# Node passes beside the gathers, node rows made at the edges and scattered: a two-part graph network on one core

## The edit

The program is laid out anew around the same sums. In a layer, 49 steps (`SLOTS`) each take four edge columns and two node units. A node unit gives every node the row that it has without incoming edges and stores it. At the edges, h[dst] (gathered anyway) is passed on and the running sum of the messages added, so the last edge of each run holds the finished node row; it is normalized and kept in SBUF (`arena`), and after the layer's node rows are stored, all 196 columns are scattered over them (`layer_pool`); columns that end no run go to spare rows of their own. The ranks of the sort stand behind the layer loop. In the second part the first hop makes x1 = layernorm(x + ...) at the gathered rows from a table that holds h2 and x side by side (512 + 512 bytes), projects it to 131 columns and scatters those; the nodes' own x1 is made in both hops, and half of the last phase (`half_args`, `half_join`) beside the second; the last phase has the other half. Loops are written out in full, and the scatters no longer have a bounds check.

The programs of the engines:

```diff
-edge_pool(pool, e0)
+layer_pool(pool, 0)
 sort_pool(pool, low_pass, by_low)
 sort_load(pool, low_pass, by_low)
-pool.wait_ge(s_whole, 1)
-edge_pool(pool, e1)
+layer_pool(pool, 1)
 sort_pool(pool, high_pass, by_src)
 sort_load(pool, high_pass, by_src)
-pool.wait_ge(s_whole, 2)
-pool.wait_ge(s_zero2, 16 * 2 * ZDMAS)
-edge_pool(pool, e2)
-pool.wait_ge(s_whole, 3)
-edge_pool(pool, e3)
-dense_pool(pool, d3)
+pool.wait_ge(s_idx, 3)
+pool.wait_ge(s_copyx, 16 * (N // 2000))
+hop_pool(pool, 0)
+hop_pool(pool, 1)
...
-edge_tensor(pe, e0)
-pe.wait_ge(s_late, 1)
-dense_tensor(pe, d1)
-edge_tensor(pe, e1)
-dense_tensor(pe, d2)
+layer_tensor(pe, 0)
+sort_tensor(pe, low_pass)
+part_tensor(pe, 0, by_dst_set, D)
+pe.wait_ge(part_summed, 1)
+layer_tensor(pe, 1)
+sort_tensor(pe, high_pass)
+part_tensor(pe, 1, by_dst_set, D)
 prep_tensor(pe, by_src_set, 1)
-edge_tensor(pe, e2)
-edge_tensor(pe, e3)
-dense_tensor(pe, d3)
+hop1_tensor(pe)
+part_tensor(pe, 2, by_src_set, H1W)
+hop2_tensor(pe)
+part_tensor(pe, 3, by_src_set, H2W)
...
-edge_vector(dve, e0)
-dense_vector(dve, d1)
+layer_vector(dve, 0)
+node_rows_out(dve, 0)
+sort_vector(dve, low_pass, 0, True)
+ends_vector(dve, 0)
+layer_vector(dve, 1)
+node_rows_out(dve, 1)
+sort_vector(dve, high_pass, 8, False)
+ends_vector(dve, 1)
...
+hop1_vector(dve)
+hop_end_vector(dve, 0, H1W)
+hop2_vector(dve)
+hop_end_vector(dve, 1, H2W)
+last_vector(dve)
```

Tables and the new functions:

```diff
-msg_sum = dram("msg_sum", [TR, W])
-hop1 = dram("hop1", [TR, W])
-hop2 = dram("hop2", [TR, W])
-n1_table = dram("n1_table", [N, D])
-x1_table = dram("x1_table", [N, D])
+h1 = dram("h1", [TR, D])
+h2x = dram("h2x", [TR, 2 * D])
+x1a = dram("x1a", [N, D // 2])
+x1b = dram("x1b", [N, D // 2])
+outa = dram("outa", [N, D // 2])
+hop1 = dram("hop1", [TR, H1W])
+hop2 = dram("hop2", [TR, H2W])
...
+SLOTS = T // QUAD
...
+arena = sb("arena", [P, T, D], of=kept)
...
 def turn_quad(pe, bank, tile):
     for j in range(QUAD):
         last = pe.transpose(quad(bank)[:, j, :], tile[:, j, 0:D], ident[:, :])
     return last
+def mix_quad(pe, bank, k, tile, w):
+    pe.matmul(ps[:, bank, :], ones_b[0:3, :], b3[:, k, :, :], start=True, stop=False, skip_group_check=True)
+    for j in range(QUAD):
+        last = pe.matmul(quad(bank)[:, j, :], tile[:, j * P:(j + 1) * P], w, start=False,
+                         stop=(j == QUAD - 1), skip_group_check=True)
+    return last
...
+def layer_pool(pool, l):
+    table = (x, h1)[l]
+    target = (h1, h2x.rearrange("n (a c) -> (n a) c", a=2))[l]
+    index, windex = ((by_dst_set.sca, by_dst_set.widx), (sca2, widx2))[l]
+    for s in range(SLOTS):
+        S = l * SLOTS + s
+        if S >= RING:
+            pool.wait_ge(turned, 2 * (S - RING) + 2)
+        for g in range(2):
+            for j in range(QUAD):
+                t = s * QUAD + j
+                pool.indirect_dma_start(
+                    got[:, S % RING, g, j, :], None, table[0:N, :],
+                    bass.IndirectOffsetOnAxis(ap=by_dst_set.gat[:, g, t:t + 1], axis=0))\
+                    .then_inc(gat[S % RING], 16)
+    for r in range(RING):
+        pool.wait_ge(rows_out[r], 16 * uses((l + 1) * UNITS, r, RING))
+    pool.wait_ge(s_zero, 32)
+    for s in range(SLOTS):
+        pool.wait_ge(row_normed, l * SLOTS + s + 1)
+        for t in range(s * QUAD, (s + 1) * QUAD):
+            pool.indirect_dma_start(target, bass.IndirectOffsetOnAxis(ap=index[:, t:t + 1], axis=0),
+                                    arena[:, t, :], None).then_inc(scattered, 16)
+    pool.wait_ge(part_summed, l + 1)
+    for b in range(2):
+        pool.indirect_dma_start(target, bass.IndirectOffsetOnAxis(ap=windex[:, b:b + 1], axis=0),
+                                merged[:, b, 0:D], None).then_inc(part_done, 16)
+    pool.wait_ge(part_done, 32 * (l + 1))
+def layer_sync(sp, l):
+    source, width = ((x, D), (h1, D))[l]
+    target = (h1, h2x)[l]
+    def load(u):
+        U = l * UNITS + u
+        if U >= RING:
+            sp.wait_ge(unit_turned, U - RING + 1)
+        sp.dma_start(xin[:, U % RING, :, :], node_rows(source, unit_base(u))).then_inc(rows_in[U % RING], 16)
+    def store(u):
+        U = l * UNITS + u
+        sp.wait_ge(unit_normed, U + 1)
+        if u == UNITS - 1:
+            sp.wait_ge(rows_out[(U - 1) % RING], ring_dma(U - 1))
+        sp.dma_start(target[unit_base(u):unit_base(u) + ROWS, 0:D].rearrange("(p j) c -> p j c", j=QUAD),
+                     res[:, U % RING, :, :]).then_inc(rows_out[U % RING], 16)
+    for u in range(UNITS + 6):
+        if u < UNITS:
+            load(u)
+        if u >= 6:
+            store(u - 6)
+def layer_tensor(pe, l):
+    for s in range(SLOTS + 1):
+        S, U = l * SLOTS + s, l * UNITS + 2 * s
+        if s < SLOTS:
+            pe.wait_ge(gat[S % RING], slot_in(S))
+            for g in range(2):
+                if S >= 1:
+                    pe.wait_ge(copied, 2 * (S - 1) + g + 1)
+                turn_quad(pe, g, got[:, S % RING, g]).then_inc(turned, 1)
+            unit_turns(pe, U)
+        if s >= 1:
+            pe.wait_ge(clipped, S)
+            if S >= 2:
+                pe.wait_ge(chained, QUAD * (S - 1))
+            mix_quad(pe, 3, l, mT[:, (S - 1) % 2, :], ww[:, 7 * l + 5, :]).then_inc(messages, 1)
+            if S >= 2:
+                pe.wait_ge(arrived, S - 1)
+            mix_quad(pe, 4, 2 + l, gT[:, (S - 1) % 2, 1, :], ww[:, 7 * l + 3, :]).then_inc(passed, 1)
+        if s < SLOTS:
+            unit_mixes(pe, l, U)
+            unit_turns(pe, U + 1)
+            pe.wait_ge(copied, 2 * S + 2)
+            if S >= 1:
+                pe.wait_ge(clipped, S)
+            for g in range(2):
+                last = pe.matmul(ps[:, 2, :], ww[:, 7 * l + g, :], gT[:, S % 2, g, :], start=(g == 0),
+                                 stop=(g == 1))
+            last.then_inc(hidden, 1)
+            unit_mixes(pe, l, U + 1)
+def unit_turns(pe, U):
+    pe.wait_ge(rows_in[U % RING], ring_dma(U))
+    if U >= 1:
+        pe.wait_ge(unit_copied, U)
+    turn_quad(pe, 5, xin[:, U % RING]).then_inc(unit_turned, 1)
+def unit_mixes(pe, l, U):
+    pe.wait_ge(unit_copied, U + 1)
+    if U >= 2:
+        pe.wait_ge(unit_normed, U - 1)
+    mix_quad(pe, 6 + U % 2, 2 + l, xT[:, U % 2, :], ww[:, 7 * l + 3, :]).then_inc(unit_mixed, 1)
+def layer_scalar(act, l):
+    def unit_copy(U):
+        act.wait_ge(unit_turned, U + 1)
+        if U >= 2:
+            act.wait_ge(unit_mixed, U - 1)
+        act.activation(xT[:, U % 2, :], ps[:, 5, :], ACT.Copy).then_inc(unit_copied, 1)
+    def unit_root(U):
+        act.wait_ge(unit_stats, U + 1)
+        act.activation(nsd[:, U % 2, :], each_row(nst[:, U % 2], 2), ACT.Sqrt, bias=eps[:, 0:1],
+                       scale=1.0 / D).then_inc(unit_sd, 1)
+    def unit_norm(U):
+        act.wait_ge(unit_scale, U + 1)
+        if U >= RING:
+            act.wait_ge(rows_out[U % RING], ring_dma(U - RING))
+        for j in range(QUAD):
+            last = act.activation(res[:, U % RING, j, :], quad(6 + U % 2)[:, j, :], ACT.Identity,
+                                  bias=nsh[:, U % 2, j:j + 1], scale=nrs[:, U % 2, j:j + 1])
+        last.then_inc(unit_normed, 1)
+    for s in range(SLOTS + 2):
+        S, U = l * SLOTS + s, l * UNITS + 2 * s
+        if s < SLOTS:
+            for g in range(2):
+                act.wait_ge(turned, 2 * S + g + 1)
+                if S >= 2:
+                    act.wait_ge(hidden, S - 1)
+                    if g == 1:
+                        act.wait_ge(passed, S - 1)
+                act.activation(gT[:, S % 2, g, :], ps[:, g, :], ACT.Copy).then_inc(copied, 1)
+        if 1 <= s <= SLOTS:
+            unit_root(U - 1)
+        if 2 <= s:
+            act.wait_ge(row_stats, S - 1)
+            act.activation(esd[:, s - 2, :], each_row(est[:, s - 2], 2), ACT.Sqrt, bias=eps[:, 0:1],
+                           scale=1.0 / D).then_inc(row_sd, 1)
+        if s < SLOTS:
+            unit_copy(U)
+        if 1 <= s <= SLOTS:
+            unit_norm(U - 2)
+        if s < SLOTS:
+            unit_copy(U + 1)
+            act.wait_ge(hidden, S + 1)
+            if S >= 2:
+                act.wait_ge(messages, S - 1)
+            act.activation(mT[:, S % 2, :], ps[:, 2, :], ACT.Relu, bias=hbias[:, l:l + 1]).then_inc(clipped, 1)
+        if 1 <= s <= SLOTS:
+            unit_norm(U - 1)
+        if s < SLOTS:
+            unit_root(U)
+        if s >= 2:
+            act.wait_ge(row_scale, S - 1)
+            for j in range(QUAD):
+                row = arena[:, (s - 2) * QUAD + j, :]
+                last = act.activation(row, row, ACT.Identity, bias=esh[:, S % 2, j:j + 1],
+                                      scale=ers[:, S % 2, j:j + 1])
+            last.then_inc(row_normed, 1)
+def layer_vector(dve, l):
+    def unit_stat(U):
+        dve.wait_ge(unit_mixed, U + 1)
+        pair_stats(dve, nst[:, U % 2], quad(6 + U % 2)).then_inc(unit_stats, 1)
+    def unit_scales(U):
+        dve.wait_ge(unit_sd, U + 1)
```

(194 more changed lines are left out.)

1490 lines of the change are left out of this document (691 added, 799 removed).

## The program it belongs to

```python
h = x @ W_enc.T + b_enc
for l in range(2):
    m = relu(concat([h[src], h[dst]], -1) @ Wm1[l].T + bm1[l])
    m = m @ Wm2[l].T + bm2[l]
    agg = segment_sum(m, dst, 50000)
    h = layer_norm(h + concat([h, agg], -1) @ Wu[l].T + bu[l], gamma[l], beta[l])
x = layernorm(x + h @ W_out.T + b_out)
for hop in range(2):                      # sums over src, gathers from dst
    h = x @ W[hop]                        # 128 -> 64
    agg, deg = h, ones
    for _ in range(hop + 1):
        agg = segment_sum(edge_weight[:, None] * agg[dst], src, 50000)
        deg = segment_sum(edge_weight[:, None] * deg[dst], src, 50000)
    y = where(deg > 0, agg / deg, 0) + b[hop]
    outs.append(where(y < 0, 0, y) + sigmoid(y @ fc[hop] + bf[hop]) * where(y > 0, 0, y))
x = layernorm(x + concat(outs, 1))
```

## Where the time went without the edit

| | |
|---|---|
| median of 3 runs | 4,030.79 us |
| profiled execution, its own time | 4,028.59 us |
| its span | 4,026.7 us |
| mean granted TensorE clock | 0.66 |
| busy: PE / VectorE / ScalarE / GpSimd | 50% / 44% / 31% / 68% |
| DMA | 482.67 MB, mean 120 GB/s |

### Its profile

The page is one execution under the profiler, slowest core; times in us unless marked ns, Lnnn a source line. Parts: engine busy times, 40 slices in busy tenths (PEclk is TensorE's granted clock), DMA queues, the critical chain, the costliest instruction groups (busy, mean ns, idle before and its releaser), DMA issues. The chain is left out here.

```text
span 4026.7 us, 52181 instructions
## 1 busy us (share of the span) xinstructions
PE 2027.5 (50%) x12363; PEld 1693.7 (42%) x12363; DVE 1754.4 (44%) x6388; ACT 1239.4 (31%) x2912; POOL 2721.1 (68%) x2779
## 2 busy tenths in 40 slices
PE   3444444479964444444899992000000000498996
PEld 2333333368853333333688882000000000497986
DVE  3433333344425333333577774111111111499999
ACT  0100111058840111101577772111111111266664
POOL 4677777767736777777676005777767777677776
PEclk8665566689976666666899996555555555656555
DMA  7433433157741111111576662111111111466664
GB/s 280 161 133 133 141 140 110 42 183 244 246 132 43 46 46 47 47 47 44 170 209 209 211 203 69 46 46 46 46 44 46 47 46 46 133 193 190 193 193 142
DMA packets 288445, 482.67 MB, mean 120 GB/s; under 512 B 65296, under 2 KB 119640, under 8 KB 288392
## 3 DMA queue, kind: packets, MB, share of 16 engines
q1 hardware_dynamic: 212712, 364.18, 27.1%
q0 software_dynamic: 75680, 117.90, 10.8%
HBM read 286.54 MB, written 208.65 MB: 123 GB/s over the span
## 5 line engine op out<-in xcount | busy, mean ns | idle before, releaser
L575 PE MATMUL ps<-part,src_eq 128*128 128x129 f32 x16 | 4.2, 442 | 1004.6 <-DMA part<-hop 1004.6
L499 POOL DMA_INDIRECT got<-n_table,st_gat x392 | 373.3, 952 | 183.5 <-issue 117.9
L507 POOL DMA_INDIRECT msg_sum<-run,st_sca x392 | 387.4, 988 | 147.3 <-issue 118.3
L499 POOL DMA_INDIRECT got<-in_x_dram,st_gat x392 | 378.3, 965 | 155.3 <-issue 116.7
L507 POOL DMA_INDIRECT hop<-run,st_sca x392 | 383.8, 979 | 119.4 <-issue 118.8
L542 PE MATMUL ps<-ident,got 128*128 128x128 f32 x784 | 177.0, 416 | 549.7 <-DMA got<-n_table,st_gat 278.3
L919 ACT ACTIVATE aT<-ps 128x512 f32<-128x512 f32 x588 | 334.8, 596 | 368.9 <-PE ps L838 363.7
L575 PEld LDWEIGHTS ps<-part,src_eq 128*128 128x128 f32 x16 | 3.6, 329 | 1005.0 <-DMA part<-hop 1005.0
L348 DVE CUSTOM_DVE_ANT_0 junk<-ps,hot 128x256 f32<-128x256 f32 x392 | 166.4, 424 | 526.4 <-PE ps L372 525.9
L542 PEld LDWEIGHTS ps<-ident,got 128*128 128x128 f32 x784 | 155.8, 222 | 559.9 <-issue 300.9
L499 POOL DMA_INDIRECT got<-x_table,st_gat x196 | 189.5, 967 | 296.8 <-SPq L1358 237.4
(11 more groups left out here) (225 smaller groups left out, 5434.7 us busy)
## 6 DMA issues: line engine op xcount, KB each, us to landing
hop<-zeros SPq DMA_DIRECT2D x66, 774.0 KB
rin<-msg_sum SPq DMA_DIRECT2D x196, 258.0 KB
xin<-in_x_dram SPq DMA_DIRECT2D x196, 256.0 KB, 3.9
msg_sum<-zeros SPq DMA_DIRECT2D x33, 774.0 KB
hin<-hop SPq DMA_DIRECT2D x98, 258.0 KB
rin<-hop SPq DMA_DIRECT2D x98, 258.0 KB
n_table<-res SPq DMA_DIRECT2D x98, 256.0 KB
hin<-n_table SPq DMA_DIRECT2D x98, 256.0 KB
```

The source lines that it names most:

```text
L499: pool.indirect_dma_start(got[:, h, g, j, 0:c], None, tab, bass.IndirectOffsetOnAxis(ap=st_gat[:, h, g, j:j + 1], axis=0)).then_inc(ph.gat ...
L507: pool.indirect_dma_start(ph.table, bass.IndirectOffsetOnAxis(ap=st_sca[:, h, j:j + 1], axis=0), run[:, h, j, :], None, bounds_check=bound ...
```

## Expected

Layer steps were put at 13 us by ScalarE's work and idle time, above GpSimd's 10.1. Start 70, two layers of 1,220, preparation 20, hops 1,020 and last phase 350 gave 3,900 us, range 3,700 to 4,080.

## On the chip

The kernel now needs 2.8% less time.

The changed kernel takes 3,918.16 us (median of 4 runs, 3,917.61 to 3,918.78) against 4,031.49 us for the kernel before on the same chip. The ratio is 0.972, 95% interval 0.9703 to 0.9736: 113 us faster, with 3,900 us forecast. The profiled execution has a span of 3,917.1 us and a mean granted clock of 0.676.

The account below looks back on a forecast made before the run.

Parts of the forecast that it names:

- GpSimd's price of 1.26 us for an indirect DMA, and that none is saved: Edge phases: GpSimd spends about 1.26 us on each indirect DMA, and all 2,352 are kept.
- 13 us for a layer step: Layer loops: each of 49 steps takes 13 us, above GpSimd's 10.1 us, so 640 us a layer.
- 640 forecast: Each layer: 49 steps taken at 13 us, 640 us a layer.
- ScalarE's 8.2 us of work: Layer step: five 512-column copies, twelve normalizations and three small roots, 8.2 us, plus 4 to 5.5 us idle.
- Ranks, scatters, sort: Behind each layer's steps: ranks about 305 us, hiding the layer's scatters, then the sort's scatters and staging, 275 us.
- 70 us forecast for the start: Kernel start, ahead of the two layers: 70 us.
- 2,530 forecast: Start of the hops: near 2,530 us, 80 later than before.
- Hops unchanged at 1,020 us: The two hops behind the layers: they stay at 1,020 us.
- 350 us for the last phase: Last phase: VectorE at about 7 us per 1,024 rows gives 350 us instead of some 550.
- VectorE's 1.69 us operation beside a computing GpSimd: Last phase: it loses this 1.69 us VectorE operation, on operands that GpSimd works beside.
- The way to a slower kernel: Layer steps: engines wait in order, TensorE at lower clock, 15 us a step, kernel 4,100 us; slower had chance 0.18.
- The three misses: Three forecast terms: hops begin near 2,530 us, hops take 1,020 us, last phase takes 350 us.

Follow-up runs that it names:

- the first attempts: Against the changed kernel: node pass behind the edge steps, VectorE's scales after the next statistics, 4,605.23 us; half of last phase behind second hop, two buffers, 4,279.21 us.

## Review

### Why the prediction was right: two overlaps paid for an uneven layer

**The main cause.** The changed kernel is 113 us faster (3,918 against 4,031 us) because half of the last phase runs beside the second hop. With that half made behind the hop, with buffers enough, the kernel took 4,083 us, 165 us more. The two halves one after the other took 211 + 335 = 546 us, against 558 us for the old last phase, so the phase did not become lighter in itself. The overlap in the layers is as large, 207 us (4,125 us with the node passes behind the edge steps), and without it too the kernel would be slower than before, but it does not quite make up for what the new order exposes: both layers together, to the first gather of the hops, end at 2,517 us instead of 2,449.

**GpSimd's price of 1.26 us for an indirect DMA, and that none is saved: held.** The layer's gathers and scatters have medians of 0.944 and 0.958 us and 0.30 us of issue. Behind each layer loop now stand the ranks of the sort, with the node rows' scatters (253 us) beneath them, and then the sort's scatters, 275 us; before, the ranks were made in the edge loops, and the sort's scatters ran on GpSimd while the dense phases of 325 us and more ran on the other engines. This price alone does not keep the layers as slow as before: with one wait taken out of the layer step (next paragraph) the hops began at 2,261 us, 188 us earlier than in the kernel before.

**13 us for a layer step: held in size, in part by luck.** The measured step was 12.4 us in both layers, the two layers with their tails 662 and 628 us (640 forecast). The forecast started from ScalarE's 8.2 us of work and added its idle time. The chain of waits shows TensorE as the base: 9.2 us in a row, then 2.3 us in which TensorE waits for ScalarE to normalize the second node unit of the step before, and in most steps 1.6 us more, as its clock went from 1.00 to 0.51 for a few us behind that wait. ScalarE did that normalization only after it had waited for the hidden product, though its input had long been there. With the normalization moved ahead of that wait, and nothing else changed, a step took 10.1 us, eight gathers, and the kernel 3,660 us. So 258 us of the changed kernel's time was this one order. The forecast saw that the engines wait for each other in order, but took the idle time as given by the work.

**Ranks, scatters, sort: held.** About 305 us were forecast for the ranks; from the end of the layer loop to their last one it was 323 us in the first layer and 298 in the second, with the node scatters (253 us) beneath them and 70.5 and 44.9 us of waiting left. The sort's scatters took 275 us. Of the 70 us forecast for the start, 29 stood before the first gather and the rest within the first layer's 662 us. The hops began at 2,517 us, 2,530 forecast.

**Hops unchanged at 1,020 us: this step failed, by 45 us.** They took 1,065 us. The first took 507 us (512 before), the second 558 us (507 before). Two things make the second longer. Its gathers went from a median of 0.944 to 1.144 us, 28 us in all (187.8 us busy before, 215.7 now). And at its end GpSimd waits for the last sums of the hop, those of runs that go on from one partition to the next, 26.3 us instead of 6.3:

```profile
L952 POOL DMA_INDIRECT got<-hop,src_gat x196 | 215.7, 1101 | 61.0 <-issue 59.4 <-DMA hop<-merged,src_widx 1.6
```

```profile
POOL hop L966 <- DVE merged L979: 32.7, 2, 26.3
```

```profile
3572.53 2.01 DMA outa<-uv
...
3575.21 2.07 DMA part<-hop
...
3579.34 0.31 DVE merged L979
```

The last rows are the chain of waits there. The load that these sums need (`part`) stands in SyncE's program behind the half's last loads and stores (`outa`), and VectorE waits about 4 us for a load in each of the half's last steps. With the half behind the hop, GpSimd's wait was 5.9 us. The timeline of the changed kernel shows which gathers are longer. First GpSimd, then VectorE, start and us:

```profile
3408.14 0.96 POOL L952 DMA_INDIRECT got<-hop,src_gat  x1 [0.30 <-issue]
3409.40 1.23 POOL L952 DMA_INDIRECT got<-hop,src_gat  x1 [0.30 <-issue]
3410.93 1.15 POOL L952 DMA_INDIRECT got<-hop,src_gat  x1 [0.30 <-issue]
```

```profile
3407.74 0.69 DVE L1039 TENSOR_TENSOR dd<-ps,hx 128x512 f32<-128x512 f32 x1
3408.46 0.76 DVE L655 BATCH_NORM_STATS2 xst<-dd 128x6 f32<-128x256 f32 x2
3409.14 0.67 DVE L1207 TENSOR_TENSOR yy<-yy,gate 128x512 f32<-128x512 f32 x1
3409.85 0.69 DVE L1209 TENSOR_TENSOR yy<-yy 128x512 f32<-128x512 f32 x1
3410.57 0.69 DVE L1212 TENSOR_TENSOR uv<-yy,uv 128x512 f32<-128x512 f32 x1
```

The gathers at 3409.40 and 3410.93 lie beside three VectorE operations with two SBUF inputs each and take 1.23 and 1.15 us. The gather before them lies beside an operation with one input in PSUM and statistics with one input, and takes 0.96. With the half's five operations of this kind cut to 8 elements and all their loads and stores kept, the median was 0.947 us, the wait at the end 16.0 us and the hop 519 us. The Trainium skill, "GPSIMD Engine Reference", section "1. Specifications", has GpSimd's SBUF interfaces shared with VectorE, with contention when a VectorE instruction has two SBUF inputs; the trace agrees, with 0.2 to 0.3 us on one gather.

**350 us for the last phase: held.** It took 335 us. Two reasons were given, and one counts. Half of its hops and their products did go out of it. That it would lose VectorE's 1.69 us operation beside a computing GpSimd came true as well, with another instruction of 0.69 us in its place, but the two halves in a row came to 546 us, so little of that saving shows in the phase.

**The way to a slower kernel** was a step of 15 us, with the engines waiting for each other and TensorE at its lower clock. The wait came, 2.3 us a step, but the loops were granted 0.89 and 0.90 of the clock and a step took 12.4 us.

The three misses, 13 us less before the hops, 45 more in them and 15 less behind them, cancel in part: the total is off by 18 us, where one step is off by 45.

What stays open: what the second hop would take with the load of its last sums ahead of the half's last steps, and how much of the old last phase's 558 us was the contention between GpSimd and VectorE; no run changed that phase.

### What to carry to other kernels

When work is merged into one loop on engines that run in order, read the chain of waits of one step: if it leaves an engine for something whose input had been ready for long, it is the place in the program that costs, and moving one piece of work ahead of a wait can be worth more than the whole change (258 us here against 113). Work pays when it is put beside a stage that another engine bounds: the two overlaps were worth 165 and 207 us, and the one in the layers 464 us once its step had lost the needless wait. The count of indirect DMAs set the floor of the step, 10.1 us. An experiment that puts such work back in a row needs its own order and enough buffers first; here the first attempts overstated the two overlaps by 480 and 196 us.

### What the runs showed of the hardware

- Indirect DMAs of 128 rows cost GpSimd the same for rows of 512 bytes (0.944 us) and of 1,024 bytes (0.947 us), and scatters of either kind 0.958 us. The longer ones that were looked at lie beside VectorE operations with two SBUF inputs: gathers of 1.15 and 1.23 us beside float32 operations on 128x512, three scatters of 1.47 us (696 to 701 us) beside bf16 products on 128x784. Beside such operations on 128x66 a scatter took 0.96 us.
- TensorE's granted clock fell behind a short idle time and came back: 1.00 up to the wait of 2.3 us, 0.51 from 1614.5 to 1618 us, 1.00 again from 1618 to 1624. Over the whole first layer loop it was 0.89, over the same loop without the wait 0.97, and in 400 us of the second layer's loop without it 1.00. A high busy share did not go with a high clock everywhere: from 3,390 us on, in the kernel before, with TensorE busy 487 of 637 us, it was 0.55. A group of eight 128-column products took 1.16 us at the full level, and 2.07 us at the lower one in the second hop.
